# Plain-sum adjacency of a graph-attention layer: loaded by GpSimd's queue with rounding on the way, into four buffers, in place of raw buffers and ScalarE casts

## What was changed

- The raw buffers, their loads from SP and the casts on ScalarE go.
- `adj_r` becomes a ring of four, filled straight from HBM by DMAs in GpSimd's queue; source and destination types differ (float32 and float32r), so the transfer rounds.
- GpSimd issues chunk m when TensorE has used chunk m - 4. The first 18 issues stand ahead of the phases (four at once, the others as TensorE frees buffers in block 0), then chunk m + 4 is issued in the step in which TensorE takes chunk m.
- `moments(t - 1)` now stands in GpSimd's program behind the issues of step i = 5 of phase t; the last three tiles' follow the loop.
- TensorE waits for the buffer's load in place of ScalarE's cast.

```diff
--- before.py
+++ after.py
 ADJ_RING = 3
-RAW_RING = 2
-ADJ_R_RING = 2
+ADJ_R_RING = 4
 EARLY_L = 9
...
         adj = [sb(f"adj{s}", [P, WIDE, P]) for s in range(ADJ_RING)]
-        raw = [sb(f"raw{s}", [P, CHUNK, P]) for s in range(RAW_RING)]
         adj_r = [sb(f"adj_r{s}", [P, CHUNK, P], F32R) for s in range(ADJ_R_RING)]
...
         adj_loaded = [sem(f"adj_loaded{s}") for s in range(ADJ_RING)]
-        raw_loaded = [sem(f"raw_loaded{s}") for s in range(RAW_RING)]
+        adj_r_loaded = [sem(f"adj_r_loaded{s}") for s in range(ADJ_R_RING)]
         l_saved, l_loaded = sem("l_saved"), sem("l_loaded")
...
         e_hi_ready, e_lo_ready, esum_steps, e_used = sem("e_hi_ready"), sem("e_lo_ready"), sem("esum_steps"), sem("e_used")
-        adj_r_ready, adj_r_used = sem("adj_r_ready"), sem("adj_r_used")
+        adj_r_used = sem("adj_r_used")
         z1_copied, z2_copied = sem("z1_copied"), sem("z2_copied")
...
 
-            def load_raw(m):
-                if m >= TILES * CHUNKS:
-                    return
-                t, c = chunk_of(m)
-                j, n = chunk(c)
-                since(sp, adj_r_ready, m - RAW_RING + 1)
-                sp.dma_start(raw[m % RAW_RING][:, 0:n, :], adj_t[t, :, j:j + n, :]) \
-                    .then_inc(raw_loaded[m % RAW_RING], 16)
-
             def store(t):
...
             load_piece(0)
-            load_raw(0)
             load_piece(1)
...
             load_piece(3)
-            load_raw(1)
             load_adj(0)
...
             load_piece(7)
-            load_raw(2)
             for j in range(TILES):
...
                 load_adj(j + ADJ_RING)
-                if j % 2 == 0:
-                    load_raw(j // 2 + 3)
                 if j == 10:
...
                     load_adj(b * TILES + j + ADJ_RING)
-                    for c in quarter_chunks(q, i):
-                        load_raw(chunk_number(t + 2, c) + RAW_RING)
                     if i == 2 and t >= 2:
...
 
-            for t in range(TILES):
+            def load_adj_r(m):
+                if m >= TILES * CHUNKS:
+                    return
+                t, c = chunk_of(m)
+                j, n = chunk(c)
+                since(pool, adj_r_used, m - ADJ_R_RING + 1)
+                nc.gpsimd.dma_start(adj_r[m % ADJ_R_RING][:, 0:n, :], adj_t[t, :, j:j + n, :]) \
+                    .then_inc(adj_r_loaded[m % ADJ_R_RING], 16)
+
+            for m in range(2 * CHUNKS + ADJ_R_RING):
+                load_adj_r(m)
+            for b, q, t in phases():
+                for i, j in enumerate(QUARTERS[q]):
+                    for c in quarter_chunks(q, i):
+                        load_adj_r(chunk_number(t + 2, c) + ADJ_R_RING)
+                    if i == 5 and t >= 1:
+                        moments(t - 1)
+            for t in range(LAST - 2, TILES):
                 moments(t)
...
 
-            def adjacency(m):
-                n = chunk(chunk_of(m)[1])[1]
-                act.wait_ge(raw_loaded[m % RAW_RING], 16 * (m // RAW_RING + 1))
-                since(act, adj_r_used, m - ADJ_R_RING + 1)
-                nc.scalar.copy(adj_r[m % ADJ_R_RING][:, 0:n, :], raw[m % RAW_RING][:, 0:n, :]).then_inc(adj_r_ready, 1)
-
             def load_l(b):
...
             piece_hi(1)
-            adjacency(0)
             copy_v(0, v_l)
...
             copy_v(1, v_r)
-            adjacency(1)
             piece_hi(4)
...
             steep(0)
-            adjacency(2)
             for j in range(TILES):
...
                     piece_hi(j + LOOK)
-                if j == 1:
-                    adjacency(3)
-                if j % 2 == 0 and 4 <= j // 2 + 3 < 2 * CHUNKS:
-                    adjacency(j // 2 + 3)
                 if j == TILES - 2:
...
                     weights_hi(g)
-                    for c in quarter_chunks(q, i):
-                        adjacency(chunk_number(t + 2, c))
                     if i == 0 and t >= 1:
...
                 s = m % ADJ_R_RING
-                pe.wait_ge(adj_r_ready, m + 1)
+                pe.wait_ge(adj_r_loaded[s], 16 * (m // ADJ_R_RING + 1))
                 if c == 0:
...
                 for k in range(n):
```

## What the kernel has to compute

```python
type_sum = adj @ x                      # both types have the same adjacency
attn_a = sigmoid(concat([type_sum, x]) @ Wa.T + ba)
attn_b = sigmoid(concat([type_sum, x]) @ Wb.T + bb)
h = x @ W_sa
scores = (h @ a_left)[:, None] + (h @ a_right)[None, :]
e = where(adj != 0, exp(-leaky_relu(scores, 0.01)), 0)
x_a = (e / (e.sum(axis=1, keepdims=True) + 1e-5)) @ h
x_b = adj @ (x @ W_gcnb) + b_gcnb
out = layernorm(x + sigmoid(attn_a * x_a + attn_b * x_b))
```

## Where the time went without the edit

| | us |
|---|---|
| three runs | 998.92, 999.09, 999.33 (median 999.09) |
| the profiled execution | 1000.1 |
| its span, first to last instruction | 998.3 |
| TensorE busy | 956.2 |
| VectorE busy | 669.7 |
| ScalarE busy | 440.8 |
| GpSimd busy | 115.0 |

### Its profile

The page is one execution under the profiler, slowest core; times in us unless marked ns, Lnnn a source line. Parts: engine busy times, 40 slices in busy tenths (PEclk is TensorE's granted clock), DMA queues, the critical chain, the costliest instruction groups (busy, mean ns, idle before and its releaser), DMA issues. The chain is left out here.

```text
span 998.3 us, 12975 instructions
## 1 busy us (share of the span) xinstructions
PE 956.2 (96%) x4356; PEld 787.7 (79%) x4356; DVE 669.7 (67%) x1249; ACT 440.8 (44%) x799; POOL 115.0 (12%) x352
## 2 busy tenths in 40 slices
PE   7898979999999999999999999999999999999993
PEld 4676658888888888788888888888888888888872
DVE  6878856668668576476585685767675675666664
ACT  4555544344355354254444444443543443544421
POOL 0000000012012102102101110120120120011113
PEclk9899979999999999999999999999999999999997
DMA  6465553333334234234244343433433332333301
GB/s 202 157 198 161 132 143 106 94 107 111 101 101 123 83 104 134 70 103 135 70 111 116 101 115 93 121 96 105 118 100 100 106 111 83 96 102 106 106 6 42
DMA packets 129570, 109.00 MB, mean 109 GB/s; under 512 B 10336, under 2 KB 100320, under 8 KB 129504
## 3 DMA queue, kind: packets, MB, share of 16 engines
q1 hardware_dynamic: 128640, 106.74, 37.8%
q10 hardware_dynamic: 864, 1.44, 0.5%
HBM read 101.32 MB, written 6.83 MB: 108 GB/s over the span
## 5 line engine op out<-in xcount | busy, mean ns | idle before, releaser
L513 PE MATMUL bank<-e_hi,x_hi 128*128 128x512 f32 (+1 forms) x728 | 275.9, 379 | 5.6 <-DVE e_lo L674 5.4
L530 PE MATMUL bank<-x_hi,adj_r 128*128 128x512 f32 x676 | 268.5, 397 | 10.9 <-DVE x_lo L639 10.8
L515 PE MATMUL bank<-e_lo,x_hi 128*128 128x512 f32 (+1 forms) x728 | 274.7, 377 | 0.0
L514 PE MATMUL bank<-e_hi,x_lo 128*128 128x512 f32 (+1 forms) x728 | 274.4, 377 | 0.0
L531 PE MATMUL bank<-x_lo,adj_r 128*128 128x512 f32 x676 | 264.8, 392 | 0.0
L337 ACT ACTIVATE e_hi<-u,c_col 128x512 fp32r<-128x512 f32 (+1 forms) x182 | 125.9, 692 | 242.6 <-DVE u L662 118.4
L674 DVE SCALAR_TENSOR_TENSOR e_lo<-u,c_col,e_hi 128x512 fp32r<-128x512 f32 (+1 forms) x182 | 129.9, 714 | 56.8 <-ACT e_hi L337 47.2
L344 ACT CAST adj_r<-raw 128x512 fp32r<-128x512 f32 (+1 forms) x182 | 105.6, 581 | 139.8 <-PE bank L531 114.7
L513 PEld LDWEIGHTS bank<-e_hi,x_hi 128*128 128x128 f32 x728 | 138.1, 190 | 35.1 <-DVE e_lo L674 9.7
L530 PEld LDWEIGHTS bank<-x_hi,adj_r 128*128 128x128 f32 x676 | 127.8, 189 | 40.1 <-DVE x_lo L639 13.4
L514 PEld LDWEIGHTS bank<-e_hi,x_lo 128*128 128x128 f32 x728 | 138.1, 190 | 25.3
(11 more groups left out here) (101 smaller groups left out, 722.5 us busy)
## 6 DMA issues: line engine op xcount, KB each, us to landing
raw<-adj_t_dram SPq DMA_DIRECT2D x156, 256.0 KB, 2.9
adj<-adj_t_dram SPq DMA_DIRECT2D x156, 256.0 KB, 2.9
out_dram<-y SPq DMA_DIRECT2D x26, 256.0 KB, 3.2
z1s<-x_dram SPq DMA_DIRECT2D x14, 256.0 KB, 3.4
raw<-adj_t_dram SPq DMA_DIRECT2D x26, 128.0 KB, 2.4
adj<-adj_t_dram SPq DMA_DIRECT2D x26, 128.0 KB, 2.2
z2s<-x_dram SPq DMA_DIRECT2D x6, 256.0 KB, 5.0
y<-x_dram SPq DMA_DIRECT2D x6, 256.0 KB, 3.8
```

The lines of the kernel that those rows point to most:

```text
L513: nc.tensor.matmul(z1[k][:, 0:n], x_hi[:, j, kk], e_hi[s][:, 0:n], start=(j == 0), stop=False)
L514: nc.tensor.matmul(z1[k][:, 0:n], x_lo[:, j, kk], e_hi[s][:, 0:n], start=False, stop=False)
L515: ins = nc.tensor.matmul(z1[k][:, 0:n], x_hi[:, j, kk], e_lo[s][:, 0:n], start=False, stop=(j == TILES - 1))
L530: nc.tensor.matmul(z2[t % 2][:, :], adj_r[s][:, k, :], x_hi[:, j, :], start=(j == 0), stop=False)
```

## Expected

TensorE was taken to bound the kernel from 420 to 965 us, VectorE's chain block 0. Terms -13.9 + 1.7 + 1.9 - 3.2 = -13.5 us gave 985.6 us for the median, range 979 to 994.

## Measured

Run time went down by 1.1%.

The changed kernel takes 987.75 us (median of four, 986.6 to 989.16), the one before 999.21 beside it (998.92 to 999.45): ratio 0.9886, with its 95% interval in square brackets [0.9869, 0.9903], here and below. The medians differ by 11.5 us. The profiled execution took 987.3 us with a span of 985.5, 12.8 less than before. Forecast were 985.6 and a range of 979 to 994.

The account below looks back on a forecast made before the run.

Parts of the forecast that it names:

- Casts and raw loads in block 0: Block 0: without casts and raw loads, the `l_rows` store and `turn` come 13.9 us earlier; -13.9 us.
- The clock: Behind the pause before `turn`: one stretch at the lower clock; +1.7 us, bounds 0 and 5.
- Four early loads: Start: GpSimd's four loads at once share the DMA engines with the first pieces; +1.9 us, or -0.5 without sharing.
- The pause at 412: At 412 us: the store no longer stands behind a raw load, so pause and lower clock go; -3.2 us.
- Casts in the steady part: Steady part: the removed casts lie beside busy TensorE, so their removal gains 0.
- GpSimd's queue: GpSimd: 182 issues of 0.4 to 2.9 us each, landing after 2.9, stay hidden; 0.
- moments behind loads: GpSimd: moments(t-1) behind loads makes VectorE wait 0.8 to 5.3 us for `norm`, covered by 7.6 us; 0.
- The end: Behind 965 us: said to have no cast of the adjacency in it; no term was given.
- GpSimd's issue: Rival, GpSimd's queue: issues near 4 us or above make it the bound, 1040 us at 5 us; chance 0.09.
- GpSimd's rounding loads: Rival, block 0: loads with rounding occupy DMA engines longer, VectorE stays at 4.1 us per j, 999 us; chance 0.07.
- chunk 0: Rival, start: GpSimd's first load holds up `spread_l`, behind chunk 0 on TensorE, by 10 us; 996 us; chance 0.04.

Follow-up runs that it names:

- e4: Kernel before, with SP issuing block 0's raw loads from chunk 3 on one step of j earlier; 989.14 us, ratio 0.9872.
- e1: Changed kernel, with GpSimd sending only chunk 0 at once and chunks 1 to 3 after ScalarE cast piece 1; 987.25 us, ratio 0.9849.
- a2: Changed kernel with chunks 1 to 3 behind piece 1, GpSimd drain before the last moments, block 0's `l_rows` store in step 8, not 22; 979.73 us, 0.9808.
- b2: Kernel before with block 0's raw loads one step earlier, `l_rows` stores ahead of raw loads, block 0's store in step 8; 983.02 us, 0.9844.
- s1: Changed kernel with each chunk's load cut into four, 728 issues in place of 182; 990.56 us, ratio 0.9889.
- e6: Kernel before, with SP storing `l_rows` ahead of the raw load of the same step in blocks 1 to 5; 998.69 us, ratio 0.9959.
- e3: Changed kernel with moments(t-1) ahead of the loads of step i = 5 in GpSimd's program; 987.23 us, ratio 0.9884.

## Review

### Why the prediction was right

*Casts and raw loads in block 0* (-13.9). The store was forecast at 103.4 and is at 103.79, `turn` at 129.6 and is at 129.74. From step 0 to `turn` the gain is 107.47 - 93.88 = 13.6 us. The size was right, and one reason in it wrong: "it waits for a load that SP could issue only when the cast before had freed a buffer". The buffer was free, and the load stood behind an adjacency load (e4). The reckoning came out all the same, since it asked what VectorE's pace is without cast and wait, and in the changed kernel that is 3.41 us. With e4's cure alone, where the casts stay, the gain to `turn` is 10.9, and -13.9 would have been 3 us too much.

*The clock* (+1.7, bounds 0 and 5). One stretch of 3.4 us came, as forecast, but not behind `turn`: it began at about 124.4, in step 25, behind a pause of 2.03 us in which TensorE waited for `e_lo`. TensorE was ahead of the chain there and idle again for 1.78 us before `turn`, so the stretch fell beside waiting; step 66 has gained 12.3 us where the terms so far gave 10.3. The runs show that this term is the least steady one: e1 had 6.8 us at the lower clock around `turn` with a pause of 3.35 us ahead of it, a2 and b2 had none with pauses of 2.36 and 3.14. The prediction's bounds of 0 and 5 hold for what was seen, and that it came to 0 in the profiled execution is luck.

*Four early loads* (+1.9). Measured +1.7 (e1). By the Trainium skill, *DMA: Bandwidth & Descriptors*, section Issuing engines are not separate DMA queues, the loads of GpSimd's queue share the 16 engines with SP's; the trace and e1 agree, since piece 1 is cast at 11.60 us with four loads beside it and by 10.5 with one. By s1 the price also hangs on how the loads are issued or cut, which the term left out.

*The pause at 412* (-3.2). Measured -3.2, and the cause shown by e6.

*Casts in the steady part, GpSimd's queue, moments behind loads* (0 each). TensorE is busy 532.00 of 532 us. An issue takes 0.54 us and lands after 3.1, in bounds of 0.4 to 2.9 for the first and above the 2.9 assumed for the second by 0.2. `norm` was late 25 times, 2.3 us in the mean and 3.9 at most, in the 0.8 to 5.3 of the forecast; e3 and s1 show that it is covered.

*The end* is the step that failed. The prediction gave it one sentence, "The end, behind 965, has no cast of the adjacency in it", and so no term. It has a drain of GpSimd's queue in it, which the change lengthens from 0.29 to 6.19 us, and 3.1 of them stand behind SP's last store. The terms -13.9, +1.9, -3.2 and a clock that cost nothing make -15.2, measured 15.9 up to the last normalisation. +1.7 of clock counted that did not come and +3.1 of end not counted partly cancel, and the forecast of -13.5 met 12.8 in the span and 11.5 in the medians. That it came so near is in this part luck.

The rivals fell: GpSimd's issue is 0.54 us and not 4; GpSimd's rounding loads do take the DMA engines longer, 44.31 MB in 20.4% of their time beside 62.42 MB in 21.4% for SP's queue, about a third more for each MB, and the engines' share rose from 0.54 to 0.68 between 34 and 124 us, but without holding VectorE up; chunk 0 did not delay `spread_l`, since step 0 lost no more than the `v_l` dot had.

### What to carry to other kernels

Where an engine waits for a load, look up on the issuing queue what stands ahead of that load and when its buffer came free, before a new queue or another engine is given the work: here two places changed in SP's program gave the time of the whole change. A queue of its own is worth having where loads and waits of other kinds would stand ahead of one another, but its first loads should not go out at once beside those that the start hangs on, and its drain should be put where that engine is idle, ahead of its last work. Small transfers on the path are sent as soon as their data is there, whatever the step their reader is in.

### What the runs showed of the hardware

- The closing DRAIN of GpSimd's queue took 0.29 us in a kernel without GpSimd DMAs, 6.19 with 182 and 8.81 with 728. All those DMAs had landed some 40 us before (the last issue starts at 933.8 or 935.8, the drain at 979.1 or 979.5), so it isn't a wait for data. It is paid once: after an early one the last took 0.29. It is no fixed price for each DMA: 182 of them brought 5.9 us, and 546 more only 2.6. What it does is not shown.
- GpSimd's issue took 527 to 721 ns in 182 cases with VectorE busy for 68% of the span, and 527 to 726 in 728. The Trainium skill, *SBUF — State Buffer*, section SBUF: two separate sides, has VectorE's two-port fast modes keep GpSimd from writing descriptors; nothing here is stretched by more than 0.2 us, and this kernel may hold no such mode.
- Loads of 256 KB with rounding from float32 to float32r land after 3.1 us, and so do those without rounding from SP in the same kernel (2.9 in the kernel before). Per MB their packets take about a third more of the DMA engines' time than those of SP's queue (20.4% for 44.31 MB, 21.4% for 62.42); whether the rounding or GpSimd's queue does that is not separated. VectorE's busy time is 669.7 us in both kernels.
- The store of 2 KB of `l_rows` begins the chain of block 0 with 11.1 us (27.8% of 40), nearly twice what the load behind it takes (6.2). It is the dearest of the small transfers here, and in a2 it is off the path.
